# Expert layers: gathers five blocks ahead, low parts of weights mostly on VectorE, experts loaded by two instructions, bias rows in all banks

## The edit

Eight edits, all in or beside the expert stages: (1) gathers are issued five blocks ahead rather than three, with the three buffers as before; (2) the low parts of W1 for 3 experts (first layer) or 6 (second) stay on GpSimd, all other W1 and all W2 go to VectorE, in three places; (3) ScalarE makes the high parts of W1 earlier and those of W2 in another order; (4) TensorE loads the block's expert numbers with one instruction for up to 12 registers; (5) bias rows take all eight PSUM banks and are put elsewhere in TensorE's order; (6) the gate factors of the first layer are computed behind the first blocks' work; (7) transposes use four banks rather than two; (8) the last additions and statistics are interleaved over the row tiles.

```diff
+    POOL_LO = (3, 6)
...
@@ GpSimd, expert_lo
-            for e in range(NEXP):
+            for e in range(POOL_LO[which]):
                 wait(M["w_hi"], 2 * NEXP * which + e + 1)
                 gp.tensor_tensor(W1L[:, e, :, :], W1R[:, e, :, :], f(W1H[:, e, :, :]), ALU.subtract).then_inc(M["w_lo"], 1)
-            for e in range(NEXP):
-                wait(M["w_hi"], 2 * NEXP * which + NEXP + e + 1)
-                gp.tensor_tensor(W2L[:, e, :, :], W2R[:, e, :, :], f(W2H[:, e, :, :]), ALU.subtract).then_inc(M["w_lo"], 1)
@@ GpSimd, expert_rows
-            for b in range(3):
+            for b in range(5):
                 gather(b)
             for b in range(n):
-                if b + 3 < n:
-                    gather(b + 3)
+                if b + 5 < n:
+                    gather(b + 5)
@@ ScalarE and VectorE, transposed; TensorE, transposes
-                PS[:, t % 2, ...]
+                PS[:, t % 4, ...]
-                if t >= 2:
-                    pe.wait_ge(TR["done"], NT * turn + t - 1)
+                if t >= 4:
+                    pe.wait_ge(TR["done"], NT * turn + t - 3)
@@ ScalarE, moe (root(1) and root(4) moved here from ahead of moe)
-            if which == 1:
-                act.wait_ge(B["y_ps"], NT * KT)
-            for e in range(4):
+            if which == 0:
+                act.wait_ge(A["m2"], NT)
+            for e in range(4 if which == 0 else NEXP):
                 w1_hi(e)
+            root((1, 4)[which])
+            if which == 0:
+                w1_hi(4)
+                w1_hi(5)
+                act.wait_ge(A["av_ps"], NT)
+                w1_hi(6)
+                w1_hi(7)
             transposed(turn, LTH)
-            for e in range(4, NEXP):
-                w1_hi(e)
             if which == 0:
                 act.wait_ge(cols_in, 16 * 11)
                 copy(gws[:, :, :, 0:NEXP], gw[:, :, :, :], gw_hi)
+            else:
+                act.wait_ge(B["y_ps"], NT * KT)
+            for e in range(3):
+                w2_hi(e)
             for half in range(2):
...
-            for e in range(3):
+            for e in range(3, 6):
                 w2_hi(e)
...
-            for e in range(3, NEXP):
+            for e in range(6, NEXP):
                 w2_hi(e)
@@ VectorE, moe, behind transposed(turn, LTH, LTL)
+            tasks = [(1, e) for e in range(POOL_LO[which], NEXP)] + [(2, e) for e in range(NEXP)]
+            lows = sum(2 * NEXP - n for n in POOL_LO[:which])
+
+            def weights_lo(n):
+                for _ in range(n):
+                    layer, e = tasks.pop(0)
+                    v.wait_ge(M["w_hi"], 2 * NEXP * which + NEXP * (layer - 1) + e + 1)
+                    wl, wr, wh = ((W1L, W1R, W1H), (W2L, W2R, W2H))[layer - 1]
+                    lo(wl[:, e, :, :], wr[:, e, :, :], wh[:, e, :, :], M["w_lo_dve"])
+
+            weights_lo(7)
             v.wait_ge(M["gt_ps"], 2 * which + 1)
...
             v.tensor_scalar(expert_i[:, 0:nb], expert_f[:, 0:nb], NEXP - 1.0, None, ALU.min).then_inc(M["routed"], 1)
+            weights_lo(1)
             v.wait_ge(M["route_ps"], 2 * which + 2)
...
-            v.wait_ge(M["gates"], which + 1)
-            if which == 0:
-                for c in range(2):
...
-                    step(v.tensor_reduce(out=gate_of[:, c, :], in_=chosen[:, :, :], axis=X_AXIS, op=ALU.add))
...
-                v.tensor_tensor(acc[:, t, :], acc[:, t, :], PS[:, 4 + t % 4, :], ALU.add).then_inc(M["acc"], 1)
+                v.tensor_tensor(acc[:, t, :], acc[:, t, :], PS[:, (4 + t) % 8, :], ALU.add).then_inc(M["acc"], 1)
...
             rows_lo(0)
             rows_lo(1)
             hidden_bias(0)
+            weights_lo(len(tasks))
+            v.wait_ge(M["gates"], which + 1)
+            if which == 0:
+                for c in range(2):
...
+                    step(v.tensor_reduce(out=gate_of[:, c, :], in_=chosen[:, :, :], axis=X_AXIS, op=ALU.add))
             for b in range(nb):
                 hidden_lo(b)
...
-            for t in range(NT):
-                v.wait_ge(M["y_in"][t // 2], 16 * (CHOICES[0] * which + K_))
...
-                norm_stats((2, 5)[which], t, acc[:, t, :])
+            for t in range(NT + K_ + 1):
+                for c in range(K_):
+                    if 0 <= t - c < NT:
+                        add_choice(t - c, c)
+                if 0 <= t - K_ < NT:
+                    v.wait_ge(M["added"], done[t - K_, K_ - 1])
+                    v.bn_stats(stats[:, t - K_, :], acc[:, t - K_, :]).then_inc(LN["dve"], 1)
+                if 0 <= t - K_ - 1 < NT:
+                    k = t - K_ - 1
+                    v.wait_ge(LN["dve"], stats_before + max(2 * k, 1))
+                    v.bn_aggr(mv[:, k, :], stats[:, k, :]).then_inc(LN["dve"], 1)
@@ TensorE, moe
             def bias_rows(t):
-                if t >= 4:
-                    pe.wait_ge(M["acc"], which * NT + t - 3)
-                pe.matmul(PS[:, 4 + t % 4, :], gatesT[0:NEXP, t * P:(t + 1) * P], b2[:, which, :],
+                pe.matmul(PS[:, (4 + t) % 8, :], gatesT[0:NEXP, t * P:(t + 1) * P], b2[:, which, :],
                           start=True, stop=True).then_inc(M["g_ps"], 1)
             pe.wait_ge(M["gt"], 3 * which + 3)
-            for t in range(4):
+            for t in range(6):
                 bias_rows(t)
...
-            for t in range(4, NT):
-                bias_rows(t)
+            bias_rows(6)
             pe.wait_ge(M["routed"], routed(which, "experts"))
-            experts = [pe.value_load(expert_i[0:1, b:b + 1], min_val=0, max_val=NEXP - 1) for b in range(nb)]
+            held = [pe.alloc_register(f"expert{which}_{b}") for b in range(nb)]
+            for b in range(0, nb, 12):
+                pe.load(held[b:b + 12], expert_i[0:1, b:min(b + 12, nb)])
+            experts = [pe.snap(r, min_val=0, max_val=NEXP - 1) for r in held]
+            pe.wait_ge(M["routed"], routed(which, "scatter"))
+            bias_rows(7)
             pe.wait_ge(M["acc"], which * NT + NT)
...
@@ TensorE, hidden(0) and out_rows(0)
-                    pe.wait_ge(M["w_lo"], 2 * NEXP * which + NEXP)
+                    pe.wait_ge(M["w_lo"], sum(POOL_LO[:which + 1]))
+                    pe.wait_ge(M["w_lo_dve"], lows + NEXP - POOL_LO[which])
...
-                    pe.wait_ge(M["w_lo"], 2 * NEXP * which + 2 * NEXP)
+                    pe.wait_ge(M["w_lo_dve"], lows + 2 * NEXP - POOL_LO[which])
```

More of the change, by code:

```diff
@@ L257, in build @@
     M = stage_semaphores("moe", "lg_ps gate_dve g_exp gates gt_ps gt g_ps acc routed route_ps w_hi w_lo b1_in "
-                         "xn_saved added x_ps x_hi x_lo h_ps h_b1 gelu t_ps t_hi t_lo y_ps y_sb",
+                         "xn_saved added x_ps x_hi x_lo h_ps h_b1 gelu t_ps t_hi t_lo y_ps y_sb w_lo_dve",
                          w_in=2, rows_in=3, rows_out=2, y_in=4)
@@ L675, in transposed @@
                 act.wait_ge(TR["ps"], NT * turn + t + 1)
-                copy(th[:, :, t * P:(t + 1) * P], PS[:, t % 2, :].rearrange("p (k n) -> p k n", k=KT), TR["hi"])
+                copy(th[:, :, t * P:(t + 1) * P], PS[:, t % 4, :].rearrange("p (k n) -> p k n", k=KT), TR["hi"])
         def w_hi_of(u, turn, raw, slot):
@@ L814, in moe @@
             out_rows(n - 1)
-        root(1)
         moe(1, 0)
@@ L921, in _ @@
         context_hi(4 * KT - 1)
-        root(4)
         moe(3, 1)
@@ L971, in transposed @@
                 v.wait_ge(TR["hi"], NT * turn + t + 1)
-                lo(tl[:, :, t * P:(t + 1) * P], PS[:, t % 2, :].rearrange("p (k n) -> p k n", k=KT),
+                lo(tl[:, :, t * P:(t + 1) * P], PS[:, t % 4, :].rearrange("p (k n) -> p k n", k=KT),
                    th[:, :, t * P:(t + 1) * P], TR["done"])
@@ L1207, in moe @@
                                    op0=ALU.add, op1=ALU.add).then_inc(M["routed"], 1)
-            v.wait_ge(M["gates"], which + 1)
-            if which == 0:
-                for c in range(2):
-                    step(v.tensor_tensor(chosen[:, :, :], gtmp[:, :, :], wide(place1[:, c, :]), ALU.is_equal))
-                    step(v.tensor_tensor(chosen[:, :, :], chosen[:, :, :], gates[:, :, :], ALU.mult))
-                    step(v.tensor_reduce(out=gate_of[:, c, :], in_=chosen[:, :, :], axis=X_AXIS, op=ALU.add))
             v.wait_ge(M["xn_saved"], 16 * which + 16)
@@ L1217, in moe @@
                 v.wait_ge(M["g_ps"], which * NT + t + 1)
-                v.tensor_tensor(acc[:, t, :], acc[:, t, :], PS[:, 4 + t % 4, :], ALU.add).then_inc(M["acc"], 1)
+                v.tensor_tensor(acc[:, t, :], acc[:, t, :], PS[:, (4 + t) % 8, :], ALU.add).then_inc(M["acc"], 1)
             v.wait_ge(M["acc"], which * NT + NT)
-            assert steps[0] == STEPS[0] + which * STEPS[1], steps
             def rows_lo(b):
@@ L1248, in moe @@
             hidden_bias(0)
+            weights_lo(len(tasks))
+            v.wait_ge(M["gates"], which + 1)
+            if which == 0:
+                for c in range(2):
```

(32 more changed lines are left out.)

## The computation

```python
def _L0_ffn_ref(x, gate_w, gate_b, w1, b1, w2, b2):          # TOP_K = 2
    gate_logits = flat_x @ gate_w + gate_b
    raw_weights = jax.nn.softmax(gate_logits, axis=-1)
    top_w, top_idx = jax.lax.top_k(raw_weights, TOP_K)
    gate_output = (one_hot * top_w[..., None]).sum(axis=-2)
    h = jax.nn.gelu(jnp.einsum('td,edh->teh', flat_x, w1) + b1, approximate=False)
    expert_out = jnp.einsum('teh,ehd->ted', h, w2) + b2
    combined = jnp.einsum('ted,te->td', expert_out, gate_output)

def _L1_ffn_ref(...):
    ...                                                        # attention with 8 heads, then layernorm
    idx = jnp.argmax(t @ Wg + bg, axis=-1)
    h = jax.nn.gelu(jnp.einsum('td,edh->teh', t, W1) + b1, approximate=False)
    y = jnp.einsum('teh,ehd->ted', h, W2) + b2
    moe = jnp.einsum('ted,te->td', y, onehot).reshape(B, S, D)
    return _layernorm(x + moe, g2, beta2)

x = x + _L0_gnn_ref(_layernorm(x), ...)
x = x + _L0_ffn_ref(_layernorm(x)[None], ...)[0]
x = x + _L1_gnn_ref(_layernorm(x), ...)
x = x + _L1_ffn_ref(_layernorm(x)[None], ...)[0]
```

## Where the time went without the edit

| | before |
|---|---|
| median of three runs | 1376.03 us |
| profiled execution, its own time | 1374.83 us |
| span of its profile | 1373.1 us |
| mean granted TensorE clock | 0.837 |
| PE busy | 878.2 us (64%) |
| DVE busy | 666.5 us (49%) |
| ACT busy | 410.8 us (30%) |
| POOL busy | 644.3 us (47%) |
| chain that ended last, PE | 37% |
| chain, DMA of gathers into BX | 8% |

### Profiler output for the unedited kernel

One profiled execution on the slowest core, in us unless ns is written; L12 is line 12 of the kernel. 1 busy time (PEld: TensorE's weight loads), 2 busy tenths in 40 slices (PEclk: granted clock), 3 DMA queues, 4 the chain that ended last, 5 costly groups with the idle time before them and its releaser, 6 DMA issues.

```text
span 1373.1 us, 13232 instructions
## 1 busy us (share of the span) xinstructions
PE 878.2 (64%) x4216; PEld 683.0 (50%) x4216; DVE 666.5 (49%) x1268; ACT 410.8 (30%) x664; POOL 644.3 (47%) x409
## 2 busy tenths in 40 slices
PE   3276799104954375562497986899999876355560
PEld 2255678003741164452376875677777655224450
DVE  4544430003666522224652247578777777772226
ACT  0201012003424022221222113566655653323220
POOL 1588878881026422221044203678585663472220
PEclk9987799655975579987698997999999999558985
DMA  9523222228670112225132103101010402412223
GB/s 268 103 17 26 0 32 1 0 0 214 176 253 31 31 54 77 77 70 207 46 100 54 54 0 100 46 16 46 17 23 16 130 10 84 154 71 70 75 69 137
DMA packets 78731, 101.49 MB, mean 74 GB/s; under 512 B 29120, under 2 KB 51904, under 8 KB 77136
## 3 DMA queue, kind: packets, MB, share of 16 engines
q1 hardware_dynamic: 51856, 76.52, 17.9%
q0 software_dynamic: 26816, 24.20, 10.1%
HBM read 65.50 MB, written 31.00 MB: 70 GB/s over the span
## 4 chain that ended last, share of the span: by engine, by line
PE 37%; DVE 24%; DMA 14%; POOL 11%; issue 9%; ACT 5%; DVEq 0%; SPq 0%; ACTq 0%; POOLq 0%
PE PS L295 21%; DMA BX<-normalised,gather_i 8%; POOL edge_table L546 8%; DMA X<-in_x 3%; DVE neg_max L1346 3%; PE PS L1746 2%; POOL expert_rows L598 2%; PE PS L1731 2%; DVE APL L932 2%; DVE XN L965 2%; PE PS L1745 2%; PE PS L1599 2%; PE PS L1720 2%; DVE stats L940 2%; PE PS L1576 2%
## 5 line engine op out<-in xcount | busy, mean ns | idle before, releaser
L546 POOL DMA_INDIRECT edge_table<-count,index x136 | 217.7, 1601 | 86.4 <-issue 36.2
L633 POOL TENSOR_SCALAR AP__176<-AP__176,rden 128x1024 f32<-128x1024 f32 x64 | 181.9, 2848 | 84.5 <-DVE rden L1351 83.8
L598 POOL DMA_INDIRECT expert_rows<-BY,scatter_i x38 | 37.4, 985 | 176.8 <-ACT BY L665 176.8
L558 POOL CAST WH<-RAW 128x512 fp32r<-128x512 f32 x30 | 23.0, 765 | 171.2 <-PE PS L295 100.4
L1346 DVE TENSOR_REDUCE neg_max<-PS 128x1 f32<-128x1024 f32 x64 | 78.2, 1222 | 34.8 <-PE PS L1720 33.8
L932 DVE TENSOR_TENSOR APL<-PS,APH 128x512 fp32r<-128x512 f32 x128 | 83.0, 680 | 24.0 <-ACT APH L665 24.0
L295 PE MATMUL PS<-XTH,WH 128*128 128x512 f32 x224 | 88.1, 443 | 6.5 <-DVE XTL L932 6.5
L1599 PE MATMUL PS<-ident,BX 128*128 128x128 f32 x152 | 28.1, 318 | 100.0 <-DMA BX<-normalised,gather_i 85.5
L665 ACT ACTIVATE APH<-PS 128x512 fp32r<-128x512 f32 x128 | 71.6, 597 | 67.9 <-PE PS L1731 43.3
L1441 PE MATMUL PS<-ident,XN 128*128 128x128 f32 x128 | 31.7, 425 | 87.5 <-DVE XN L965 39.5
L295 PE MATMUL PS<-XTL,WH 128*128 128x512 f32 x224 | 84.8, 428 | 0.0
(11 more groups left out here) (257 smaller groups left out, 2470.3 us busy)
## 6 DMA issues: line engine op xcount, KB each, us to landing
edge_table<-zeros SPq DMA_DIRECT2D x2, 4096.0 KB, 21.5
YT<-expert_rows SPq DMA_DIRECT2D x12, 512.0 KB, 6.8
CT<-edge_table SPq DMA_DIRECT2D x8, 512.0 KB, 6.1
CT<-edge_table POOLq DMA_DIRECT2D x8, 512.0 KB, 7.5
counts<-CT SPq DMA_DIRECT2D x8, 512.0 KB, 6.9
W1R<-in_L_ffn_w SPq DMA_DIRECT2D x8, 512.0 KB, 7.5
W2R<-in_L_ffn_w SPq DMA_DIRECT2D x8, 512.0 KB, 5.4
normalised<-XN SPq DMA_DIRECT2D x2, 2048.0 KB, 7.4
```

The source lines that it names most:

```text
L546: gp.indirect_dma_start(out=tables[r], out_offset=bass.IndirectOffsetOnAxis(ap=index[:, c:c + 1], axis=0), in_=count[:, c:c + 1], in_offse ...
L598: gp.indirect_dma_start(out=y_d[:, :], out_offset=bass.IndirectOffsetOnAxis(ap=scatter_i[:, b:b + 1], axis=0), in_=BY[:, g % 2, :], in_off ...
L633: gp.tensor_scalar(AP_[:, i % 4, :], AP_[:, i % 4, :], rden[:, i % 4:i % 4 + 1], None, ALU.mult).then_inc(B["norm"], 1)
```

## A guess before measuring

Block rounds were taken as bound by a gather issued behind an earlier scatter, afterwards by TensorE's own work. Savings 86 + 9 + 10 + 12 - 10 = 107 us take 1376 to 1269, taken as 1267 us, range 1244 to 1293.

## Measured

The edit saved 12.2% of the run time.

The changed kernel takes 1209.12 us (median of four runs, 1207.77 to 1211.1) against 1375.97 us for the kernel before on the same chip. The ratio is 0.8785, 95% interval 0.8765 to 0.8804: 167 us less. The forecast was 1267 us (1244 to 1293), so the direction was right and the gain 58 us larger.

The account below looks back on a forecast made before the run.

Parts of the forecast that it names:

- The round after the change: Block loops of both expert layers: gather leaves the path, rounds fall from 6.96 to about 4.1 us, thirty save about 86 us.
- GpSimd holding up VectorE: Row normalisation, 11.86 us while GpSimd made low parts: these come earlier and fewer, an estimated 10 us saved in two layers.
- Low parts on VectorE: 23 low parts move to VectorE: about 7 us lost on the first layer's last five, 3 us elsewhere.
- Register loads: Ahead of the block loops: two instructions replace 23 single loads (9.27 us), leaving perhaps 2; with the second layer, 9 us saved.
- Bias rows, banks and final sums: Expert layers: bias rows in all banks, four banks for transposes and interleaved final sums save an estimated 12 us together.

## Afterwards

### Why the prediction gave the right direction and too small a gain

The main cause of the 167 us is that the gather of a block's rows left the path of the block loop. The prediction said so. It priced this step at 86 us; put alone into the kernel before, issuing the gathers five blocks ahead rather than three took 111 us away (1268.95 us, ratio 0.9193), and taking it alone out of the changed kernel cost 109 us. That is two thirds of the outcome. Two terms of the prediction were sized too small: this one by 25 us, and the one for VectorE instructions that GpSimd's work makes longer by 18 us (10 expected, 28 measured). The other 15 of the 58 us by which the forecast of 1267 us missed the measured 1209 were not isolated.

**The round after the change (mis-sized).** The prediction took the round of 6.96 us, subtracted the 2.9 us that TensorE had waited for the gather, and got 4.1 us. The measured round is 3.49 us with TensorE busy throughout, and 30 rounds at 3.47 us saved make 104 us rather than 86. A difference of two means was the wrong price. In the old window TensorE worked at a mean granted clock of 0.92, a mix of 2.4 GHz and stretches behind its waits at 1.2 GHz (0.51 from 566.40 to 569.90 us, for example), in which a piece of 0.28 us took 0.41; those slower pieces stayed in the 4.1 us. An estimate from the mean: with 0.92 out of the two levels 1 and 0.5, 16% of the 132.3 us were at the lower one, and at full clock that work would have taken 10.6 us less, 0.56 us of each of the 19 rounds and so nearly all of the 0.6 us. When the waits went, the clock stayed at 1.00 (2.4 GHz) for the whole 66.19 us of 19 rounds. This agrees in direction with the Trainium skill, "TensorE: Matmul & The Clock Gate", section "What's actually happening", by which an idle array falls to 1.2 GHz and a busy one is given 2.4 GHz. The better price stood in the old chain (start us, us, what):

```profile
489.30 0.45 PE PS L1599 x4
...
622.24 2.83 PE PS L295 x18
```

The products of one block take 2.83 us at full clock and the transposes of its gathered rows 0.45 us; beside them a round has only the transposes of its hidden rows, 0.22 us in the changed kernel, together 3.5 us.

**GpSimd holding up VectorE (mis-sized, the larger miss of the fronts).** The prediction allowed an estimated 10 us in both layers together for a faster normalisation and charged 10 us for the low parts that VectorE took over. With GpSimd made as busy as before by 23 subtractions that nothing reads, the changed kernel took 1240.07 us, 28 us more. The step missed that the compare and routing instructions behind the normalisation were held up just as it was: three compares of 128x512 took 2.7 to 2.8 us each and now take 0.7, one instruction on 128x16 took 2373 ns and now takes 174. The same work on VectorE, 128x1024 at 1.22 us, is also half as long as on GpSimd, where three took 7.10 us. The Trainium skill, "SBUF — State Buffer", section "Who interferes with whom", says that a VectorE instruction with two inputs in SBUF contends with a GpSimd instruction that reads SBUF, that one in a two-port mode contends with GpSimd, and that whichever issues first keeps the shared ports for the whole instruction. The traces agree: the long ones read two operands from SBUF or are tensor_scalar, while in the attention stage of the kernel before VectorE's 128 subtractions with one operand in PSUM took 0.67 to 0.69 us each, those beside GpSimd instructions on 128x1024 too (start us, us, engine, line, operation):

```profile
998.86 5.68 POOL L633 TENSOR_SCALAR AP__176<-AP__176,rden 128x1024 f32<-128x1024 f32 x2
...
1002.04 0.69 DVE L932 TENSOR_TENSOR APL<-PS,APH 128x512 fp32r<-128x512 f32 x1 [1.47 <-ACT APH L665]
```

Not all of the hold is gone: in front of the second layer GpSimd still makes six low parts, and three normalisation steps of VectorE on 128x8 numbers take 1.22, 1.79 and 2.27 us there against 0.18 us in the first layer. What moving the low parts to VectorE brought by itself was not measured; the run shows what it costs to have GpSimd busy there.

**Low parts on VectorE (about right).** The prediction charged 7 us for the last five low parts in front of the first block's second half and 3 us for the rest. The five take 5.67 us in the chain, and the way from the first transposes to the fourth ones grew from 12.8 to 17.3 us, 4.5 us. Seven more stand in VectorE's way to the gate logits in each layer (5.68 and 2.27 us in the first), but TensorE's logits were ready only 1.3 us ahead of them there and 2.8 us in the second layer. As an estimate from these three differences the low parts cost about 9 us.

**Register loads (right in sum).** The prediction gave 9 us to loading the block's expert numbers by two instructions, 7 in the first layer and 2 in the second. With single loads put back the kernel took 1220.81 us: 8 us more by the ratios, 14 us between the profiled spans, and all that the fronts of the two layers show of it is in the first, with its 23 registers.

**Bias rows, banks and final sums (one part had no effect).** The prediction gave 12 us to bias rows in all banks, transposes in four banks and interleaved sums together. With the bias rows back in four banks the kernel took 1211.23 us at a ratio of 0.8765, no different from the changed kernel: in both, the eight rows are 14.4 us of TensorE's time in the path, and the number of banks only changes what stands between them. The final sums gave 5.0 and 2.0 us between the same places of the two traces.

Gathers 111 us, GpSimd's hold on VectorE 28 us and register loads 8 us make 147 us of 167. They were measured one by one against different kernels, each to about 5 us, so the sum is rough. The other 20 us, from which the cost of the low parts on VectorE is already taken, were not isolated. From the traces alone, 3.8 us of high parts of W1 on ScalarE left the front of the first layer (four copies stood in the chain between the transposes and the logits), the sums gave 7 us, and the transposes in four banks run closer together; which share each has was not tried, nor were the later gate factors.

### What to carry to other kernels

When one engine issues both the load for a later block and the store of an earlier one, in program order, look at which store each load stands behind: here the buffers were there already, and moving the load two places forward in the queue, with no more memory, was worth 8% of the kernel. Price a loop that is about to lose its wait from one undisturbed round at full clock, not from the old round less its mean wait. Before work is given to GpSimd because it is idle, look for VectorE instructions several times longer than the same shape elsewhere in the trace: their cost can belong to GpSimd's work, as 28 us did here. Taking that work onto VectorE, where it cost an estimated 9 us, can be the cheaper way.

### What the runs showed of the hardware

- A VectorE instruction on 128x16 numbers took 2.37 us beside GpSimd's 128x1024 subtractions and 0.17 us without them, and a compare of 128x512 2.7 to 2.8 us against 0.69 us. The added time was 2.0 to 2.2 us in each of them, and in each lane_of of 128x1024 (3.31 against 1.22 us), whatever the size of VectorE's instruction, so short steps lose the most for their size. GpSimd's subtractions beside them took 2.72 us each (8.16 us for three), against 2.37 us (7.10 us for three) in the changed kernel.
- TensorE's 23 single register loads took 9.27 us, 0.40 us each, in the kernel before and a 12.72 us gap when put back into the changed one; two loads of up to 12 registers left a gap of 0.53 us in TensorE's timeline. The 15 single loads of the second layer left 3.76 us of issue in the kernel before and 0.40 us when put back, so what they cost depends on what stands around them.
- Twice the rate of gathers and scatters did no harm: a block each 3.49 us moved 144 GB/s in the window of 19 rounds, against 76 GB/s before, with TensorE never waiting.
